# A selective scan with channels on the partitions and its exponentials in PSUM

**Profiler page.** One profiled execution on the slowest core, in us unless ns is written; L12 is line 12 of the kernel. 1 busy time (PEld: TensorE's weight loads), 2 busy tenths in 40 slices (PEclk: granted clock), 3 DMA queues, 4 the chain that ended last, 5 costly groups with the idle time before them and its releaser, 6 DMA issues.

```text
span 323.9 us, 3314 instructions; the slowest of 8 cores (319.0 to 323.9 us)
## 1 busy us (share of the span) xinstructions
PE 204.5 (63%) x1028; PEld 159.3 (49%) x1028; DVE 277.3 (86%) x412; ACT 134.6 (42%) x268; POOL 145.2 (45%) x83
## 2 busy tenths in 40 slices
PE   0465943518415306256779956695927876999995
PEld 0334932315214304135567634473625445999994
DVE  1887799999999999999987799978999989795442
ACT  1058966512652132207345763425211483734320
POOL 1920243743743293806224578116832624296540
PEclk9998555555555555555589999558678796999999
DMA  7997000000000000000002202100110000332300
GB/s 164 305 326 275 6 0 0 0 0 0 0 0 2 0 0 1 0 0 3 0 0 74 60 1 36 30 2 0 32 32 0 2 0 1 62 79 75 62 4 16
DMA packets 8176, 13.36 MB, mean 41 GB/s; under 512 B 944, under 2 KB 5344, under 8 KB 8160
## 3 DMA queue, kind: packets, MB, share of 16 engines
q1 hardware_dynamic: 8016, 12.77, 14.5%
q10 hardware_dynamic: 144, 0.39, 0.5%
HBM read 12.86 MB, written 0.29 MB: 41 GB/s over the span
## 4 chain that ended last, share of the span: by engine, by line
DVE 48%; PE 26%; issue 20%; ACT 3%; DMA 2%; POOL 1%; DVEq 0%; ACTq 0%; POOLq 0%
DVE E L958 18%; PE y_acc L523 6%; DVE D L924 5%; DVE E L952 4%; PE h L504 4%; DVE WC L966 3%; DVE SC L964 3%; DVE E L950 3%; DVE Xn L781 2%; DVE D L353 2%; DMA X<-in_x 2%; DVE Xn L1047 2%; PE h L506 2%; PE h L507 2%; PE h L508 2%
## 5 line engine op out<-in xcount | busy, mean ns | idle before, releaser
L958 DVE TENSOR_TENSOR_SCAN E<-D,E 128x520 f32<-128x520 f32 x64 | 106.4, 1703 | 0.0
L703 ACT ACTIVATE E<-c_spread,absA 128x512 f32<-128x512 f32 x60 | 42.3, 711 | 77.3 <-PE c_spread L497 59.2
L424 POOL TENSOR_TENSOR WC<-WC,Ct 128x1024 f32<-128x1024 f32 x16 | 45.1, 2833 | 45.8 <-ACT WC L705 29.1
L504 PE MATMUL h<-h2T,WE 128*128 128x256 f32 x144 | 45.9, 463 | 20.1 <-DVE Xn L1047 9.1
L353 POOL TENSOR_TENSOR D<-D,E 128x1024 f32<-128x1024 f32 x10 | 32.1, 3207 | 45.9 <-DVE D L924 45.9
L496 PE MATMUL u_spread<-CUH,sel 32*128 32x256 f32 x48 | 19.3, 406 | 46.9 <-DVE D L924 46.7
L504 PEld LDWEIGHTS h<-h2T,WE 128*128 128x128 f32 x144 | 31.0, 230 | 31.4 <-DVE Xn L1047 11.5
L496 PEld LDWEIGHTS u_spread<-CUH,sel 32*128 32x128 f32 x48 | 13.4, 280 | 49.5 <-issue 49.5
L438 POOL TENSOR_TENSOR S<-S,CUF 128x512 f32<-128x512 f32 x16 | 24.5, 1544 | 23.9 <-ACT S L752 13.1
L496 PE MATMUL c_spread<-CUH,sel 32*128 32x256 f32 x60 | 25.2, 424 | 6.4 <-issue 3.4
L705 ACT ACTIVATE WC<-c_spread,negA 128x256 f32<-128x256 f32 x56 | 28.0, 500 | 0.0
(11 more groups left out here) (192 smaller groups left out, 470.0 us busy)
## 6 DMA issues: line engine op xcount, KB each, us to landing
WE<-in_wexp SPq DMA_DIRECT2D x18, 386.0 KB, 12.6
CUF<-gate_rows SPq DMA_DIRECT2D x32, 128.0 KB, 3.2
cs<-in_consts SPq DMA_DIRECT2D x1, 606.0 KB, 8.0
wmod_sb<-in_wmod ACTq DMA_DIRECT2D x1, 384.0 KB, 5.3
cs<-in_consts SPq DMA_DIRECT2D x1, 264.0 KB, 7.4
X<-in_x SPq DMA_DIRECT2D x1, 256.0 KB, 6.2
out<-X SPq DMA_DIRECT2D x2, 128.0 KB, 2.4
gate_rows<-gT SPq DMA_DIRECT2D x2, 16.0 KB, 1.4
```

Source lines behind the costliest of these rows:

```text
L424: gp.tensor_tensor(tiles(WC[i % WRING][:, :], TB), tiles(WC[i % WRING][:, :], TB), blk(Ct, b).unsqueeze(1).broadcast_to([P, G, TB]), ALU.m ...
L504: last = mm(to, W[e][:, cols], h2T[0][:, :], start=True, stop=True)
L703: last = A(e_out, e_in, ACT.Exp, scale=by)
L958: own(V.tensor_tensor_scan(zz[:, r], D0[v % RING][:, r], zz[:, r], 0.0, ALU.subtract, ALU.min))
```

**Old kernel.**

| what | before |
|---|---|
| median of 3 runs | 325.34 us (324.94 to 327.35) |
| span of the profiled execution, slowest core | 323.9 us (all cores 319.0 to 323.9) |
| VectorE (DVE) busy | 277.3 us, 86% |
| TensorE matmul (PE) busy | 204.5 us, 63% |
| ScalarE (ACT) busy | 134.6 us, 42% |
| GpSimd (POOL) busy | 145.2 us, 45% |
| chain that ended last | DVE 48%, PE 26%, issue 20% |

**Computes.**

```python
h = layernorm(x) * (1 + ca) + sa
xc, z = split(h @ in_proj_w.T + in_proj_b)
xs = silu(causal_conv(xc))                       # 4 taps
A = -exp(clip(A_log, -5, 2))                     # (128, 32)
B, C = xs @ B_w.T + B_b, xs @ C_w.T + C_b        # 32 states each
dt = clip(softplus(xs @ dt_w.T + dt_b), 0.001, 0.2)
for t in range(512):
    state = clip(state * exp(dt[t, :, None] * A) + dt[t, :, None] * B[t] * xs[t, :, None], -10, 10)
    y[t] = einsum('n,dn->d', C[t], state)
out = (y * silu(z)) @ out_w.T + out_b + h
x = x + ga * (ln_g * layernorm(out) + ln_beta)
f = layernorm(x) * (1 + cb) + sb
gates = softmax over the two largest of f @ Wg
x = x + gb * (sum_e gates[e] * ((silu(f @ W1[e] + b1[e]) * (f @ W11[e] + b11[e])) @ W2[e] + b2[e]) + shared(f))
```

**Modification.** A partition now holds a channel, and one segment of 129 columns in the free dimension holds one state's chunk: a seed column and two columns for each of the 64 steps. The 32 states are taken in five groups of 6 or 7, which with 4 chunks and 2 blocks makes 40 units (`NU`), each with one scan instruction of 6 x 129 or 7 x 129 columns. The rows of B and C are stored to DRAM and read back broadcast to all partitions by DMA, one load for each group and block. ScalarE computes each state's exponentials by an instruction of its own, 128 columns wide, from SBUF into one of two PSUM buffers of two banks each, and the scan runs in place there. GpSimd multiplies B by dt x xs and C by the inverse exponentials; VectorE makes D (exponentials x GpSimd's product) and the products that are summed. The sum over states is accumulated by matmuls with a permutation matrix. The spreading matmuls, the splits into fp32r parts and the copies of the carried state go. The experts use plain fp32 matmuls in both blocks, their second layer with tokens on the output partitions; SiLU is made of a tanh and an identity on ScalarE and one more VectorE pass, without a change of the activation table. The first loads are cut up and reordered, and the experts' weights are loaded after the first rows of B and C.

```diff
...
+SIZES = [6, 6, 6, 7, 7]
+FIRST = [sum(SIZES[:i]) for i in range(len(SIZES))]
+NG = len(SIZES)
+GM = max(SIZES)
+STEPS = NB * NG
+NU = STEPS * KC
+HALF = NU // NB
+SEG = 2 * CHUNK + 1
+BRING = CRING = 3
+IRING = 2
+SRING = 4
...
+    def unit(u, beside=()):
+        step, k = divmod(u, KC)
+        ahead = [("exp", u + 1), ("ub", u + 1)] if u + 1 < NU else []
+        out = [("seed", u)]
+        if u:
+            out += [("prod", u - 1)]
+            out += [("wc", u)]
+            if u % KC == 0:
+                if step % NG == 0:
+                    out += [("ysum_last", u - 1)]
+                else:
+                    out += [("ysum", step - 1)]
+                out += [("load_c", step + CRING - 1)] * (step + CRING - 1 < STEPS)
+            elif step % NG == NG - 1:
+                out += [("ysum_part", u - 1)]
+        out += [("d", u)] + ahead + list(beside)
+        if k == 0:
+            out += [("load_b", step + BRING - 1)] * (2 <= step + BRING - 1 < STEPS and step > 0)
+        if step + 1 < STEPS:
+            out += inverses(step + 1)[k]
+        out += [("scan", u)]
+        if k == KC - 1 and u < HALF:
+            out += [("save", u)]
+        return out
...
+        EB = [bank(f"e_{i}", 2) for i in range(2)]
+        YSA = bank("y_sum")
+        F = [bank(f"f{i}") for i in range(3)]
...
+            def rows(step, row0, tile):
+                b, g = divmod(step, NG)
+                n0, n = FIRST[g], SIZES[g]
+                src = BCD[row0 + n0:row0 + n0 + n, b * TB:(b + 1) * TB]
+                return sp.dma_start(tile[:, 0:n * TB].rearrange("p (n t) -> p n t", t=TB),
+                                    src.unsqueeze(0).broadcast_to([P, n, TB]))
+
+            def store_rows(b):
+                sp.wait_ge(s("bc_ready"), b + 1)
+                sp.dma_start(BCD[:, b * TB:(b + 1) * TB], blk(BC, b)).then_inc(bc_stored[b], 16)
+                sp.wait_ge(bc_stored[b], 16)
...
+                if what == "load_b":
+                    if i >= BRING:
+                        sp.wait_ge(s("d_done"), KC * (i - BRING + 1))
+                    rows(i, 0, Bt[i % BRING]).then_inc(b_loaded[i % BRING], 16)
+                elif what == "load_c":
+                    if i >= CRING:
+                        sp.wait_ge(s("ysum_done"), i - CRING + 1)
+                    rows(i, N, Ct[i % CRING]).then_inc(c_loaded[i % CRING], 16)
+                elif what == "steps":
+                    store_rows(i)
...
-                if what == "d0" and not by_vector(i):
-                    pool.wait_ge(s("ub_done"), PAIRS * (i + 1))
-                    pool.wait_ge(s("exp_done"), PAIRS * (i + 1))
-                    make_d0(gp, i).then_inc(s("d0_ready"), 1)
+                if what == "ub":
+                    step, k, b, n0, n = where(i)
+                    pool.wait_ge(s("u_ready"), b + 1)
+                    pool.wait_ge(b_loaded[step % BRING], 16 * (step // BRING + 1))
+                    r = chunk(Bt[step % BRING], n, k)
+                    u = U[:, b * TB + k * CHUNK:b * TB + (k + 1) * CHUNK]
+                    gp.tensor_tensor(r, r, u.unsqueeze(1).broadcast_to([P, n, CHUNK]), ALU.mult
+                                     ).then_inc(s("ub_done"), 1)
...
+                    step, k, b, n0, n = where(i)
+                    pool.wait_ge(s("inv_done"), sum(SIZES[j % NG] for j in range(step + 1)))
+                    pool.wait_ge(c_loaded[step % CRING], 16 * (step // CRING + 1))
+                    r = chunk(Ct[step % CRING], n, k)
+                    gp.tensor_tensor(r, r, chunk(IV[step % IRING], n, k), ALU.mult).then_inc(s("wc_done"), 1)
...
-            def spread(dst, b, g, c0):
-
-                q, j = divmod(g, N // DL)
-                r, cols = slice(q * N, (q + 1) * N), slice(c0, c0 + TB)
-                mm(dst, sel[r, j * P:(j + 1) * P], CUH[b][r, cols], start=True, stop=False)
-                return mm(dst, sel[r, j * P:(j + 1) * P], CUL[b][r, cols], start=False, stop=True)
-
...
-                    if b == 0:
-                        last = mm(to, W[e][:, cols], h2T[0][:, :], start=True, stop=True)
-                    else:
-                        mm(to, W1H[e][:, cols], h2H[:, :], start=True, stop=False)
-                        mm(to, W1H[e][:, cols], h2L[:, :], start=False, stop=False)
-                        last = mm(to, W1L[e][:, cols], h2H[:, :], start=False, stop=True)
+                    last = mm(dst[:, m * TB:(m + 1) * TB], W[e][:, c0 + m * P:c0 + (m + 1) * P], h2T[b][:, :],
+                              start=True, stop=True)
...
+                    for j in range(BT):
+                        last = mm(YACC[b][:, j * D:(j + 1) * D], HID[x % 2][:, m * TB + j * P:m * TB + (j + 1) * P],
+                                  W[e][:, 2 * H + m * D:2 * H + (m + 1) * D], start=False,
+                                  stop=e == NE - 1 and m == MH - 1, skip_group_check=True)
                 last.then_inc(s("second_done"), 1)
...
+                if what == "exp":
+                    step, k, b, n0, n = where(i)
+                    if i == 0:
+                        act.wait_ge(s("guard_ready"), 1)
+                    elif i == 1:
+                        act.wait_ge(s("bc_ready"), 1)
+                    else:
+                        act.wait_ge(s("prod_done"), i - 1)
+                    act.wait_ge(s("c_ready"), b + 1)
+                    c = CC[:, b * TB + k * CHUNK:b * TB + (k + 1) * CHUNK].unsqueeze(2).broadcast_to([P, CHUNK, 2])
+                    for j in range(n):
+                        last = A(EB[i % 2][:, j * SEG + 1:(j + 1) * SEG].rearrange("p (t w) -> p t w", w=2), c, ACT.Exp,
+                                 scale=absA[:, n0 + j:n0 + j + 1])
                     last.then_inc(s("exp_done"), 1)
...
+                elif what == "inv":
+                    step, j = i
+                    b, g = divmod(step, NG)
+                    if step >= IRING:
+                        act.wait_ge(s("wc_done"), KC * (step - IRING + 1))
+                    act.wait_ge(s("c_ready"), b + 1)
+                    A(IV[step % IRING][:, j * TB:(j + 1) * TB], blk(CC, b), ACT.Exp,
+                      scale=negA[:, FIRST[g] + j:FIRST[g] + j + 1]).then_inc(s("inv_done"), 1)
...
+                        last = A(S[i % SRING][:, m * TB:(m + 1) * TB], h1_bank(i)[:, m * TB:(m + 1) * TB], ACT.Tanh,
+                                 scale=0.5, bias=HB[:, e * MH + m:e * MH + m + 1])
+                    last.then_inc(s("th_ready"), 1)
+                    act.wait_ge(s("th_ready"), i + 1)
+                    A(S[i % SRING][:, :], S[i % SRING][:, :], ACT.Identity, scale=0.5, bias=half[:, :]).then_inc(s("s_ready"), 1)
...
+                if what == "seed":
+                    step, k, b, n0, n = where(i)
+                    dve.wait_ge(s("exp_done"), i + 1)
+                    to = segs(EB[i % 2], n)[:, :, 0]
+                    if k:
+                        if k == 1 and step % NG == 0:
+                            dve.wait_ge(s("r_ready"), b + 1)
+                        own.wait()
+                        own(V.tensor_tensor(to, segs(EB[(i - 1) % 2], n)[:, :, SEG - 1],
+                                            R[b][:, k * N + n0:k * N + n0 + n], ALU.mult))
+                    elif b:
+                        own(V.tensor_copy(to, SC[:, n0:n0 + n]))
+                    else:
+                        own(V.memset(to, 0.0))
+                elif what == "d":
...
-                    V.tensor_tensor(seg(D0[v % RING])[:, 2 * j:2 * j + 2, :, 2:SEG:2],
-                                    u_bank(i)[0][:, :].rearrange("p (g k t) -> p g k t", g=2, k=KC),
-                                    blk(Bt, b).rearrange("p (k t) -> p k t", k=KC).unsqueeze(1)
-                                    .broadcast_to([P, 2, KC, CHUNK]), ALU.mult).then_inc(s("ub_done"), 1)
-                elif what == "d0" and by_vector(i):
-                    dve.wait_ge(s("ub_done"), PAIRS * (i + 1))
-                    dve.wait_ge(s("exp_done"), PAIRS * (i + 1))
-                    make_d0(V, i).then_inc(s("d0v_ready"), 1)
+                        dve.wait_ge(s("d_set"), 4)
+                    dve.wait_ge(s("ub_done"), i + 1)
+                    V.tensor_tensor(segs(DD[i % 2], n)[:, :, 1:SEG:2], segs(EB[i % 2], n)[:, :, 1:SEG:2],
+                                    chunk(Bt[step % BRING], n, k), ALU.mult).then_inc(s("d_done"), 1)
...
-                    for v, g in side:
-                        r = slice(k * G * SEG, (k + 1) * G * SEG)
-                        zz = E2[v % RING]
-                        own.wait(1)
-                        own(V.tensor_tensor_scan(zz[:, r], D0[v % RING][:, r], zz[:, r], 0.0, ALU.subtract, ALU.min))
+                    step, k, b, n0, n = where(i)
+                    own.wait()
+                    dve.wait_ge(s("d_done"), i + 1)
+                    e = EB[i % 2][:, 0:n * SEG]
```

(222 more changed lines are left out.)

539 lines of the change are left out of this document (194 added, 345 removed).

**Forecast.** The prediction took VectorE to bound the kernel where the change acts, and summed start 31, first half 74, second half 124 and tail 69 to 298 us, range 279 to 320.

**Effect.** The kernel now needs 4.3% more time.

The changed kernel takes 340.51 us (median of 5 runs, 337.66 to 348.12) against 325.34 before: ratio 1.043, 95% interval 1.038 to 1.048. The ratio compares the means of the runs and leaves out the one of 348.12 us, which fell in a slower state of the chip. The prediction was 298 us, range 279 to 320, faster. The profiled execution of the changed kernel has a span of 335.8 us on its slowest core (319.6 to 335.8 over the cores), against 323.9 before.

The account below looks back on a forecast made before the run.

Parts of the forecast that it names:

- VectorE held up by GpSimd, 29.6 us: In the scan stretch: GpSimd holds up VectorE's SBUF-only operations, 64 x 0.46 = 29.6 us; exponentials in PSUM should escape it.
- A unit of 3.5 us: Scan units: 3.4 us of VectorE, about 3.2 of ScalarE; chained exponential, seed and product make about 3.5 us each.
- The rival that I named, 0.5 us an exponential: ScalarE's 128-column exponentials cost 0.5 us, a unit 4.9, the time about 335 us; slower overall was given 0.10.
- First half, 74 us from its first scan: First block's scan: 20 units, together with the second half's preparation, take 74 us.
- one trip through DRAM at the start: Start: B rows pay a DRAM trip while normalization shrinks and splits and spreads go; first scan near 31 us, for 44.
- Second half, 124 us: Second block's scan: six units with the middle chain, 40 us, then 14 with one expert each, 84 us.
- six units with the middle chain at 40 us and 14 with one expert each at 84: Second half's parts: the 14 take 6 us each, with 1.9 us more of VectorE and TensorE at a lower clock.
- Tail, 69 us: After the second block's scan: plain fp32 experts of 2.6 us, 5 us more in all, against splits saved: about 69.

**Why the prediction was wrong: the rows' rate, then the tail.**

The main cause of the slower time is the DMA of the broadcast rows of B and C. They are read from DRAM in pieces of 1 KB; in the stretches in which the scan waited for them they moved at 116 and 126 GB/s, with the DMA engines fully busy. With the rows of each load laid one behind the other in DRAM, so that the same bytes are read in pieces of 6 or 7 KB, and nothing else changed, the kernel took 312.03 us instead of 340.51, 4.2% less than the kernel before instead of 4.3% more. The second cause is the tail, the stretch from the gate of the second block (where its summed scan is multiplied by silu(z)) to the end, which lost 22.7 us. Against the kernel before, the start and the first half were 11.1 us shorter and the second half as long; the rows took most of what the scan should have gained, and the tail lost more than was left.

- **VectorE held up by GpSimd, 29.6 us: right.** The prediction said that scans on SBUF were stretched while GpSimd worked and that operands in PSUM would escape. The scans' time fell from 106.4 to 75.1 us with almost the same columns, and each of the two lengths stays near its minimum (1,755 to 2,044 ns for 774 and 903 columns) while GpSimd works. The Trainium skill, GPSIMD Engine Reference, Specifications, says that GpSimd shares its SBUF interfaces with VectorE, with contention when a VectorE instruction has two SBUF inputs; the traces agree, with 1,208 to 3,917 ns for scans with both inputs in SBUF. The trace before bears the reading out scan by scan: the 39 scans with no GpSimd instruction beside them took at most 1,244 ns, and the 18 that took 2,231 ns or more each ran beside GpSimd for over 1.1 us; together they lost 30.2 us against the median of 1,241 ns. Seven more met a GpSimd instruction for part of their time and were not stretched.
- **A unit of 3.5 us: right.** Units of six states came every 3.28 us and units of seven every 3.7, and an exponential took 353 ns. The rival that I named, 0.5 us an exponential, did not come.
- **First half, 74 us from its first scan: 96.8, and the failed step.** The prediction charged the B rows with one trip through DRAM at the start and gave the 20 loads of 768 or 896 KB no rate. By the packet records of the slowest core's trace, the ten loads of the first half, 8.4 MB, took 53.2 us of a DMA engine (mean of the 16), and the weights, 7.1 MB, another 20.4: 73.6 of the 82 us from 23 to 106 us, where 20 units are 70 us of work. VectorE was not the limit of this stage any more (from 70 to 96 us it was busy for 9.9 us); the DMA engines were, and the 26.4 us in which GpSimd waited for the fourth group's B rows are the difference made visible. With long pieces the same loads took 28.5 us, the first scan began at 29.0 us (34.8 with short pieces, 31 predicted), and the first half took 77.9 us, near the 74 of the prediction.
- **Which wait ends last is not why it is long.** The trace showed 18 weight loads issued between 40.7 and 68.8 us, ahead of the rows that were waited for, and my first reading was the order of the queue. The order has a part in it: of the wait from 70.8 to 97.2 us, 11 us passed before these rows were issued, and 15 while they moved. But with the weights moved behind two more groups of rows the kernel took 337.61 us (ratio to the kernel before 1.027, for 1.043 unedited), and with the weights at the front, as before the change, 339.04 (1.032): the wait for the most part changed its place and stayed. Of the edits tried, only faster rows shortened it much.
- **The size of a piece is not the whole price.** By the same packet records a piece of 1,024 bytes took 46 ns at the median, one of the weights' 3,088 bytes 122 ns, and in the run with long pieces one of 6,144 bytes 234 ns: nearly in proportion to the bytes. The slow stretches come from pieces that were held up. From 27 to 40 us 15% of the 1 KB pieces took over 200 ns, up to 1,725 ns, and made up 64% of the engines' time; from 104 to 110 us, when rows moved at 333 GB/s, these were 0.7%. The Trainium skill, DMA: Bandwidth & Descriptors, Specifications, gives 512 bytes as the least transfer for line rate; the 333 GB/s reached with pieces of 1 KB agree with it, and the 116 and 126 GB/s of the other stretches show that pieces above it do not assure the rate. So laying the rows contiguously is shown to help, and why is open: the longer pieces, the halved pitch of the rows in DRAM, or fewer reads to be held up. As the same pieces at the same pitch ran at 116 and at 333 GB/s, something that changes during the run must come in too; what the other cores load at that moment is a candidate that no run tried.
- **Second half, 124 us: 118.1 from gate to gate, right in size and partly by luck.** It was 117.8 before. The prediction had six units with the middle chain at 40 us and 14 with one expert each at 84; the trace has 30 and 85. The 84 was meant as VectorE's work beside a slower TensorE, but VectorE was busy for 30.8 of the 40 us from 180 to 220 us, and for 6.6 its seeds waited for exponentials that ScalarE had placed behind the experts' tanh. This is read from the trace; no run tried it.
- **Tail, 69 us: the second failed step.** I priced an expert at TensorE's work, 2.6 us, and added 5 us against splits saved. From the gate of the second block to the end it took 86.1 us, for 63.4 before. The steady step of an expert was 3.05 us, for 2.29 before: the hidden product (VectorE's product of an expert's two first-layer branches) waits for matmuls that TensorE's program places behind the second layer of the expert before, which waits for that expert's own hidden product. With those matmuls moved ahead, the step was 2.62 us, as priced, and the kernel took 332.83 us, a ratio to the kernel before of 1.013 instead of 1.043. The rest is TensorE's own work in plain fp32 (2.62 against 2.29 us) and the stretch from the gate of the scan to the experts' gate values of the second block, 21.9 us against 15.0, where the second block's normalization is woven with whole experts of the first; this last part was read from the trace and not tried.
- **Together.** With long pieces and the matmuls moved ahead the kernel took 306.58 us, 6.0% less than before and inside the predicted range of 279 to 320. The scan's mechanism was worth what the prediction said, and its time of 298 us lacked the two terms.

**What to carry to other kernels.**

When a change puts a transfer where matmuls had spread data on the chip, multiply out its bytes for each stage, at the lowest rate that a similar load has shown, and set that against the stage's compute time; a load that is only "off the path" in latency can bound a stage by rate. Lay what one load reads contiguously where the layout is free. When a wait follows a big transfer on the same queue, look at GB/s beside the DMA engines' busy share before blaming the order: here the engines were fully busy at a low rate, and reordering mostly moved the wait. Before a low rate is put down to a price for each piece, compare the median time of a piece with the mean: here the median was near the full rate, and a few held-up pieces made the mean. In a pipeline of in-order engines, price a step by its loop through the engines, not by the busiest engine's work alone.

**What the runs showed of the hardware.**

Broadcast rows read from DRAM in pieces of 1 KB moved at 116, 126 and 333 GB/s on one core in three stretches of one run, and in pieces of 6 or 7 KB at 174 GB/s in the first stretch and 369 GB/s in a later one, each time with the DMA engines at least 0.9 busy. The median 1 KB piece took 46 ns in the slow stretches and in the fast one. A scan of 520 fp32 columns with both inputs in SBUF took at most 1,244 ns alone and up to 3,917 ns beside GpSimd; with one input and the output in PSUM, 903 columns took at most 2,044 ns while GpSimd worked. The cores of one run differ more than before, 319.6 to 335.8 us against 319.0 to 323.9, and with the long pieces they lie between 296.0 and 309.1 us, so pieces alone do not explain that spread.
